# A graph network with an attention gate on one core: bias rows, reloads and an edge sort rearranged

## The chip, the cores and the metric

The kernel runs on one core of a Trainium2 chip. Five engines work side by side and are told apart as in the profile: PE (TensorE, with PEld for its weight loads), DVE (VectorE), ACT (ScalarE), POOL (GpSimd) and SP (SyncE, which here only issues transfers). The metric is the device time of one execution in microseconds (us), lower is better.

## The reference

Four pairs of layers, each added to a residual x of 3125 nodes by 256 features. The change touches the third pair and what prepares it. With N = 3125, 50000 edges for the graph layers and 32768 edges plus 3125 loops for the attention:

```python
x = x + _L2_gnn_ref(_layernorm(x), edge_index, W1l, b1, W1r, W2l, b2, W2r)   # two sums over the neighbours
x = x + _L2_ffn_ref(_layernorm(x)[None], W_gat, ..., edge_index)[0]
x = x + _L3_gnn_ref(_layernorm(x), W, b, edge_index)                        # (sum of xt[src]) / (deg + 1)

def _L2_ffn_ref(x, ...):                      # attention over the edges scores 4 experts a node
    h = (x_flat @ W_gat).reshape(M, HEADS, NUM_EXPERTS)
    e = leaky_relu(a_src[src] + a_dst[dst], 0.2)
    ee = exp(e - segment_max(e, dst)[dst])
    alpha = ee / (segment_sum(ee, dst)[dst] + 1e-16)
    agg = segment_sum(h[src] * alpha[:, :, None], dst) + b_gat
    scores = _layernorm(agg, ln_gamma, ln_beta).mean(heads)
    w, topk_i = softmax(top_k(scores, 2))
    for ei in range(4):
        hh = gelu(x @ W1[ei] + b1[ei])                    # 256 -> 512, all nodes
        out += where(topk_i == ei, w, 0).sum(-1) * (hh @ W2[ei] + b2[ei])    # 512 -> 256
    return out
```

## The kernel before

Nodes are cut into NT = 25 tiles of 125 rows. Work comes in phases; a phase is a block in which every engine has its own queue, and the next begins when all engines have left it. All matmuls touched here are float32.

**The dense sums** (`dense_sum`). The sum over neighbours is a product with a table of edge counts, read in 32 steps (`CELL_STEPS`, numbered 0 to 31; the last two belong to the short last chunk). In a step SP loads two uint16 tables, DVE adds them into float32 (L1054), PE multiplies. DVE adds for step k once PE has finished step k-2. Behind each addition DVE runs a piece of side work, `aside.on_vector(dve, k)`. After the steps 6, 11, 16, 21, 26 and 31 it also takes the sums of a chunk out of PSUM.

**The edge sort.** The attention needs its 35893 edges in order of target. They lie in TG = 281 columns of 128 lanes and are sorted by two digits, `DIGITS = (64, 50)`. A pass counts each digit value (`totals`, L311), takes prefix sums on PE (`prefix`), then numbers the edges (`place`): for each value a comparison (L344), a scan (L349) and a product (L354), in groups of 22 values (first pass) or 16 (second), each group closed by two halves of a reduction (L362). `place` and `totals` are generators, and every `yield` ends a step's piece. Then POOL sends the 281 columns with one indirect transfer each (`send`, L374). The first pass is numbered in the expert stage of the first pair (`NumberingInExperts`), the second in the sum L2g_sum1 (`NumberingInSum`, as side work). Its 281 sends are spread as `beside` work over the phases behind it: 72 in L2g_hidden, 36 in L2g_rows, 36 in L2g_own, and the remaining 137 at the head of the sum L2g_sum2.

**The reach of nodes** (`Reach`, side work of L2g_sum2). When all sends have landed, ACT loads the sorted edges (L502 to L507); at step `LANES_STEP` = 26 DVE finds each node's lane (`lanes_of`, L550 to L553), at step 27 it cuts the segments, POOL fetches 25 rows (L533), and behind the last step DVE counts in them where each node ends (`ends_of`, L582). Then follows the phase L2f_norm.

**The attention and the experts** (`attention_scores` with `DenseExperts`). In one phase PE and ACT run the four experts in 28 units (7 chunks of nodes for each expert): PE multiplies the hidden layer of unit g (L2242), then the outputs of unit g-1 (L2229), each tile of those opened by a bias matmul (L2227, one row of ones times one row of bias, float32); ACT applies Gelu (L2278) and copies outputs out of PSUM (L2255, L2261). Outputs of experts 0 and 3 are kept in the arena, those of 1 and 2 are stored to DRAM by ACT in pairs of tiles (L2265). Beside that POOL gathers the rows of the 281 edge columns in eight batches (L2386), DVE turns each batch into sums, and ACT computes its exponentials (L2414) behind the unit that `EXPS_AT = (7, 10, 14, 17, 21, 24, 26)` gives, the eighth batch after all experts. At the end come a chain between DVE, PE and ACT and 25 gathers on POOL. The phase L2f_gat_norm (`finish`) normalizes the scores and picks experts; in it SP loads three parameter rows and then the two stored experts (L2306). In the phase L3g_norm SP loads `wk` and `row_bias` (L1108, L1110), DVE waits for both, then goes through the nodes in 7 quads of 4 tiles: it adds the four experts times their gates (L2319), takes statistics, normalizes, and PE transposes and multiplies.

## Time and profile before

| | us |
|---|---|
| median of 3 runs (4955.69 to 4968.41) | 4962.27 |
| the profiled execution | 4972.14 |
| its span in the trace | 4970.3 |

Times in the trace are microseconds from the start of the span. The second pair's sum L2g_sum1 lies at 2646 to 2921, L2g_sum2 at 3129 to 3437, the attention with the experts at 3476 to 3964, its normalization at 3964 to 3991 and L3g_norm at 3991 to 4108. PE is busy for 3482.4 us of the span (70%), POOL for 2532.3 (51%), DVE for 1924.0 (39%), ACT for 672.5 (14%). In the rows a line such as L2319 is a line of the kernel above, an arrow in brackets says how long the engine had been idle and what ended that.

### The profile page before, as it was taken

Reading aid. Unit: us, or ns where it says so; the run is one execution under the profiler, and the core shown is the slowest. Engines: PE = TensorE matmul, PEld = TensorE weight load, DVE = VectorE, ACT = ScalarE, POOL = GpSimd, SP = SyncE. Lnnn points to the kernel's source line nnn. Section 1 sums busy time; section 2 is a strip of 40 time slices with the busy share of each in tenths; the row PEclk is TensorE's granted clock in tenths of the full one; section 3 lists DMA queues with packets and bytes.
Section 4 is the critical chain, followed back from the end, with each engine's and each line's share of the span. In section 5 each row is a group of like instructions: output and inputs, shape, how many; then the busy total and the mean of one; then the engine's idle time right before and its main releaser. Section 6 shows DMA issues by size and latency. Waiting matters only on the chain. (4 is left out here: it accounts for less than half of the span.)

```text
span 4970.3 us, 42300 instructions
## 1 busy us (share of the span) xinstructions
PE 3482.4 (70%) x15088; PEld 2432.4 (49%) x15088; DVE 1924.0 (39%) x3567; ACT 672.5 (14%) x1217; POOL 2532.3 (51%) x1927
## 2 busy tenths in 40 slices
PE   3534000897989629589898988896999429954990
PEld 3423000444434517478664446786555227854780
DVE  8967000232333576410486741334011263330006
ACT  0000000002444303100121000000222100001230
POOL 2887887666666565467620036783777300013005
PEclk9999999998999759799999999997999769977995
DMA  8223553552122249444104410442121014405663
GB/s 328 1 18 96 119 136 69 159 150 36 1 18 7 29 111 222 122 157 145 42 1 144 146 43 10 156 146 62 32 61 40 20 48 165 145 29 150 213 211 92
DMA packets 419812, 482.11 MB, mean 97 GB/s; under 512 B 230005, under 2 KB 353251, under 8 KB 408766
## 3 DMA queue, kind: packets, MB, share of 16 engines
q1 hardware_dynamic: 207518, 338.43, 20.8%
q0 software_dynamic: 170368, 33.97, 9.5%
q10 hardware_dynamic: 41760, 107.53, 5.7%
q8 instruction: 101, 1.65, 0.1%
q14 instruction: 65, 0.53, 0.0%
HBM read 343.21 MB, written 136.23 MB: 96 GB/s over the span
## 5 line engine op out<-in xcount | busy, mean ns | idle before, releaser
L374 POOL DMA_INDIRECT attention_edges_by_digit<-arena x562 | 615.6, 1095 | 631.4 <-SPq L141 411.5
L734 POOL DMA_INDIRECT edge_weights<-arena x392 | 656.2, 1674 | 370.2 <-DMA edge_weights<-arena 207.6
L734 POOL DMA_INDIRECT edge_counts<-arena x392 | 631.0, 1610 | 224.9 <-issue 135.5
L1054 DVE TENSOR_TENSOR arena<-arena 128x2500 f32<-128x2500 uint16 (+2 forms) x128 | 346.0, 2703 | 593.7 <-PE L0g_sum_sum L989 182.3
L989 PE MATMUL L0g_sum_sum<-arena 125*128 125x500 f32 (+1 forms) x700 | 266.4, 542 | 417.1 <-DVE arena L1054 417.1
L1417 PE MATMUL L0g_mlp_out<-arena 128*128 128x500 f32 (+1 forms) x1008 | 384.8, 545 | 55.7 <-DVE arena L1371 43.3
L989 PEld LDWEIGHTS L0g_sum_sum<-arena 125*128 125x128 f32 x700 | 125.3, 191 | 553.7 <-DVE arena L1054 417.2
L1852 POOL DMA_INDIRECT arena<-results_by_expert,arena x100 | 132.0, 1320 | 418.0 <-issue 411.8
L2386 POOL DMA_INDIRECT arena<-gat_src_rows,arena x282 | 271.4, 962 | 139.8 <-issue 139.8
L1417 PEld LDWEIGHTS L0g_mlp_out<-arena 128*128 128x128 f32 x1008 | 182.2, 192 | 258.3 <-issue 245.7
L993 PE MATMUL L2g_sum_sum<-arena 125*125 125x256 f32 x1250 | 275.0, 384 | 25.4 <-DVE arena L1054 25.4
L993 PE MATMUL L3g_sum_sum<-arena 125*125 125x256 f32 x1250 | 273.0, 382 | 10.2 <-DVE arena L1054 10.2
L993 PE MATMUL L1g_sum_sum<-arena 125*125 125x256 f32 x1250 | 272.8, 382 | 10.3 <-DMA arena<-edge_weights 10.3
L989 PE MATMUL L2g_sum_sum<-arena 125*128 125x500 f32 (+1 forms) x700 | 265.0, 541 | 9.9 <-DVE arena L1054 9.9
L993 PEld LDWEIGHTS L2g_sum_sum<-arena 125*125 125x125 f32 x1250 | 237.9, 190 | 62.6 <-DVE arena L1054 26.2
L993 PEld LDWEIGHTS L3g_sum_sum<-arena 125*125 125x125 f32 x1250 | 236.7, 189 | 46.5 <-DVE arena L1054 10.6
L993 PEld LDWEIGHTS L1g_sum_sum<-arena 125*125 125x125 f32 x1250 | 236.6, 189 | 46.5 <-DMA arena<-edge_weights 10.7
L1617 POOL IOTA arena<- 1x30 int32 (+1 forms) x2 | 0.3, 154 | 485.1 <-ACTq L141 480.2
L819 DVE TENSOR_TENSOR arena<-equal_t,arena 128x2048 bf16<-128x2048 f32 x98 | 224.0, 2285 | 5.9 <-DVE arena L837 4.9
L2229 PE MATMUL L2f_gat_sums_out<-arena 128*125 128x256 f32 x800 | 199.9, 392 | 0.0
L989 PEld LDWEIGHTS L2g_sum_sum<-arena 125*128 125x128 f32 x700 | 125.5, 191 | 148.7 <-issue 138.6
L2242 PE MATMUL L2f_gat_sums_hidden<-arena 128*128 128x500 f32 (+1 forms) x448 | 175.4, 545 | 3.2 <-DMA arena<-in_L_ffn_W 3.2
(432 smaller groups left out, 5176.4 us busy)
## 6 DMA issues: line engine op xcount, KB each, us to landing
arena<-edge_counts SPq DMA_DIRECT2D x240, 625.0 KB, 5.0
arena<-in_L_ffn_w SPq DMA_DIRECT2D x84, 512.0 KB, 4.5
edge_weights<-arena ACTq DMA_DIRECT2D x25, 1562.5 KB, 5.4
edge_counts<-arena ACTq DMA_DIRECT2D x24, 1562.5 KB, 34.5
arena<-edge_weights SPq DMA_DIRECT2D x30, 1250.0 KB, 5.5
arena<-in_L_ffn_expert_w SPq DMA_DIRECT2D x90, 256.0 KB, 3.3
arena<-rows_by_expert SPq DMA_DIRECT2D x70, 256.0 KB, 3.7
results_by_expert<-arena ACTq DMA_DIRECT2D x70, 256.0 KB, 4.4
```

Of the source, the lines that this page charges most:

```text
L374: pool.indirect_dma_start(table, bass.IndirectOffsetOnAxis(ap=self.slot[k][:, t:t + 1].bitcast(U32), axis=0), self.rec[k][:, t:t + 1], Non ...
L734: pool.indirect_dma_start(self.tables[k], bass.IndirectOffsetOnAxis(ap=self.idx[:, t:t + 1].bitcast(U32), axis=0), self.val[:, t:t + 1], N ...
L819: tt(eq[:, h, 0:WIN * WIN * LANES].rearrange("p (t f) -> p t f", t=WIN), across(ps_t[:, h, :], WIN), over(edges.idx_f[:, w * WIN:w * WIN + ...
L989: last = pe.matmul(ps[:, h, m, 0:cols], rows[:, s, m * LANES:(m + 1) * LANES], now[0:P, at:at + cols], start=start, stop=stop)
L993: last = pe.matmul(ps[0:P, h, j, 0:D], now[0:P, at + j * P:at + (j + 1) * P], rows[:, s, :], start=start, stop=stop)
L1054: dve.tensor_tensor(cells[:, k % n_f, 0:w], raw[:, k % n_raw, 0, 0:w], raw[:, k % n_raw, 1, 0:w], ALU.add).then_inc(converted, 1)
L1417: last = pe.matmul(ps[:, fo, 0:cols], w[:, k, fo * LANES:(fo + 1) * LANES], rhs[:, k, at:at + cols], start=(i == 0), stop=(i == len(parts) ...
L1617: pool.iota(index_i, pattern=[[1, tiles]], base=0, channel_multiplier=0).then_inc(set_, 1)
L1852: pool.indirect_dma_start(self.rows[:, t % RING, i, :], None, self.table, bass.IndirectOffsetOnAxis(ap=self.slots[:, i, t:t + 1].bitcast(U ...
L2229: last = pe.matmul(out, self.h[:, g % 2, m, j * P:(j + 1) * P], self.w2[x % 2][:, m, :], start=False, stop=(m == self.m - 1))
L2242: last = pe.matmul(self.ps_h[:, u % 4, 0:cols], self.w1[x % 2][:, k, m * LANES:(m + 1) * LANES], self.yt[:, k, at:at + cols], start=(k == ...
L2386: pool.indirect_dma_start(to, None, table, bass.IndirectOffsetOnAxis(ap=at.bitcast(U32), axis=0))\
```

## The change

- **Bias rows.** The four experts' output biases are loaded once, three times over (L2216 of the changed kernel); DVE splits them into three bfloat16 rows whose sum is the float32 bias (`on_vector`, 12 instructions of 3 x 1024 and one memset), and the bias matmul becomes one of three bfloat16 rows. PE waits once for `rows_ready`.
- **Kept experts.** Experts 0 and 1 stay in the arena, 2 and 3 are stored. The table of stored rows is laid out by partition (`"(p t) d"` for `"(t p) d"`), so that a pair of tiles is 2 KB in a row and the reload 25.6 KB in a row. The reload is issued by ACT, at the head of the normalization.
- **Parameters.** The attention's three parameter rows, `wk` and `row_bias` are loaded by SP at the head of the attention phase; L3g_norm waits for none of them. The normalization's buffers lie where the first experts' weights were.
- **Adding.** The gated sum adds both kept experts for all 25 tiles first (`add_inside`, 50 instructions), and in each quad only the two reloaded ones.
- **Digits.** `DIGITS = (80, 40)`. In the second pass both halves of a group's reduction run in one piece (`split` is false). `prefix` moves from step 7 to step 5, and POOL sends 36 columns in L2g_sum1 already, which leaves 101 for L2g_sum2.
- **Reach.** `LANES_STEP` 26 becomes 21, and the three parts of `ends_of` run at the steps 29, 30 and 31 instead of behind the sum.
- **Exponentials.** `EXPS_AT` becomes (5, 9, 12, 16, 19, 23, 25, 26): all eight lie between units.

```diff
-DIGITS = (64, 50)
+DIGITS = (80, 40)
...
             for half in (slice(0, TG // 2), slice(TG // 2, TG)):
-                yield
+                if split or half.start == 0:
+                    yield
                 st.done(st.eng.tensor_reduce(to[:, half], self.hot[:, 0:m, half].rearrange("p b i -> p i b"), AX.X, ALU.add))
...
-        if step == len(CELL_STEPS):
-            for i in range(3):
+        for i in range(3):
+            if step == ENDS_STEP + i:
                 self.ends_of(dve, st, i)
...
-FOLD_STEP, LANES_STEP = 2, 26
+FOLD_STEP, LANES_STEP, ENDS_STEP = 2, 21, 29
...
+        if gated:
+            combine.add_inside(dve)
         for q, (first, n) in enumerate(quads()):
...
+        self.b2 = a.take(self.e * D // 2, rows=3).bitcast(BF16)
+        self.rows_of_ones = a.take(P + 3, rows=3).bitcast(BF16)[:, 0:P]
+        spare = kept[self.inside[-1]].rearrange("p t d -> p (t d)")
...
-        return self.table[i * N:(i + 1) * N, :].rearrange("(t p) d -> p t d", p=P)
+        return self.table[i * N:(i + 1) * N, :].rearrange("(p t) d -> p t d", p=P)
...
+    def on_vector(self, dve, st):
+        st.done(dve.memset(self.rows_of_ones, 1.0))
+        dve.wait_ge(self.rows_loaded, 16)
+        for i in range(3):
+            mine = self.c["ident"][0:3, i:i + 1]
+            st.then(dve.tensor_copy(self.short, self.rest))
+            st.then(dve.tensor_copy(self.part, self.short))
+            if i == 0:
+                st.done(dve.tensor_scalar_mul(self.dealt, self.part, mine))
+            else:
+                st.done(dve.scalar_tensor_tensor(self.dealt, self.part, mine, self.dealt, ALU.mult, ALU.add))
+            if i < 2:
+                st.done(dve.tensor_tensor(self.rest, self.rest, self.part, ALU.subtract))
+            st.all()
+        st.then(dve.tensor_copy(self.b2, self.dealt))
+        dve.sem_inc(self.rows_ready, 1)
...
+            if g == 0:
+                pe.wait_ge(self.rows_ready, 1)
...
-                pe.matmul(out, self.ones[self.row(x), 0:P], self.b2[self.row(x), :], start=True, stop=False)
+                pe.matmul(out, self.rows_of_ones, self.b2[:, x * D:(x + 1) * D], start=True, stop=False)
...
-EXPS_AT = (7, 10, 14, 17, 21, 24, 26)
+EXPS_AT = (5, 9, 12, 16, 19, 23, 25, 26)
...
             @block.scalar
             def _(act):
+                gated.load(act)
                 act.wait_ge(asked, 1)
...
         dense_sum(nc, "L2g_sum1", c, Arena(arena, TMP_AT, ROW_AT), adjacent, y, features=agg_t, scale=inv_row,
-                  aside=NumberingInSum(order, 1, 0, 7, 3))
+                  beside=(order, 1, 36),
+                  aside=NumberingInSum(order, 1, 0, 5, 3))
...
-        kept = [y, None, None, a.take(NT, D, rows=P)]
+        wk = a.take(2, D)
+        kept = [y, a.take(NT, D, rows=P), None, None]
...
-                   product=(wk, w["L3_gnn_W"], (row_bias, w["L3_gnn_b"]), acc))
+                   product=(wk, None, (row_bias, None), acc))
```

Where instructions stand now, at two places. First DVE's queue at the end of L2g_sum2; L1054 (L1055 in the changed kernel) is the addition of two tables for a step, L550 the lane search, L582 (L583) the counting of ends, the last rows belong to the next phase. Before:

```order
L1054 TENSOR_TENSOR arena<-arena 128x2500 x2
L1054 TENSOR_TENSOR arena<-arena 128x1625
L1054 TENSOR_TENSOR arena<-arena 128x1500
L1038 SCALAR_TENSOR_TENSOR arena<-L2g_sum_sum,inverse_degree,arena 125x256 x4
L1042 BN_STATS row_stats<-arena 125x6 x4
L1038 SCALAR_TENSOR_TENSOR arena<-L2g_sum_sum,inverse_degree,arena 125x256
L1042 BN_STATS row_stats<-arena 125x6
L582 TENSOR_SCALAR arena<-arena,nodes_reach 125x281 x25
L587 SCALAR_TENSOR_TENSOR arena<-arena 125x25
```

In the changed kernel:

```order
L583 TENSOR_SCALAR arena<-arena,nodes_reach 125x281 x9
L1055 TENSOR_TENSOR arena<-arena 128x1625
L583 TENSOR_SCALAR arena<-arena,nodes_reach 125x281 x9
L1055 TENSOR_TENSOR arena<-arena 128x1500
L1039 SCALAR_TENSOR_TENSOR arena<-L2g_sum_sum,inverse_degree,arena 125x256 x4
L1043 BN_STATS row_stats<-arena 125x6 x4
L583 TENSOR_SCALAR arena<-arena,nodes_reach 125x281 x7
L588 SCALAR_TENSOR_TENSOR arena<-arena 125x25
```

The 25 counts stood behind everything and now stand in three parts between the last additions, ahead of the sum's last tile.

Second SP's queue from the end of the attention (L2381) to the first load of the next sum (L968). Before:

```order
L2381 DMA attention_sums<-arena 128x384
L141 UNCONDITIONAL_BRANCH
L2542 UNCONDITIONAL_BRANCH
L2545 DMA arena<-in_L_ffn_b_gat 125x16
L2545 DMA arena<-in_L_ffn_ln_gamma 125x16
L2545 DMA arena<-in_L_ffn_ln_beta 125x16
L2306 DMA arena<-results_by_expert 125x25x256 x2
L141 UNCONDITIONAL_BRANCH
L1101 UNCONDITIONAL_BRANCH
L1108 DMA arena<-in_L_gnn_W 128x2x256
L1110 DMA row_bias<-in_L_gnn_b 125x256
```

and in the changed kernel ACT's, from its last store of an expert's rows to the square roots of the scores' normalization (L2615):

```order
L2289 DMA results_by_expert<-arena 125x256
L2461 ACT_TABLE_LOAD
L2461 ACTIVATE arena<-arena 20x256
L2463 ACTIVATE arena<-arena 128x40
L141 UNCONDITIONAL_BRANCH
L2611 UNCONDITIONAL_BRANCH
L2330 DMA arena<-results_by_expert 125x6400 x2
L2615 ACT_TABLE_LOAD
L2615 ACTIVATE arena<-arena 125x25
```

Every load has left SP's queue here; the two of the experts' rows stand at the head of ACT's normalization (L2330), now 125 x 6400, and nothing stands ahead of DVE's additions in L3g_norm.

## Rows read from the trace of the kernel before

**Rows 1.** Stretches: busy us (xinstructions) PE, PEld, DVE, ACT, POOL; granted clock, DMA share, GB/s

```profile
3132.00:3360.00 228.00, 227.81 (x1045) 197.87 (x1046) 87.06 (x72) 0.00 (x0) 183.27 (x132) 0.99 0.46 159
...
4024.00:4108.00 84.00, 41.76 (x150) 32.13 (x150) 75.30 (x233) 8.50 (x21) 0.00 (x0) 0.69 0.00 1
```

**Rows 2.** Timeline of DVE in L2g_sum1: start, us, engine, line, instruction, idle before

```profile
2777.06 2.76 DVE L1054 TENSOR_TENSOR arena<-arena 128x2500 f32<-128x2500 uint16 x1 [0.94 <-PE L2g_sum_sum L989]
...
2780.91 4.78 DVE L362 TENSOR_REDUCE arena<-arena 128x141 f32<-128x2256 f32 x1
...
2905.78 9.46 DVE L362 TENSOR_REDUCE arena<-arena 128x140 f32<-128x2240 f32 x2
...
2920.33 0.48 DVE L1030 TENSOR_TENSOR arena<-L2g_sum_sum,arena 128x125 f32<-128x125 f32 x2
```

**Rows 3.** Timeline of L2g_sum2 on POOL, DVE and ACT's queue

```profile
3124.10 0.95 POOL L374 DMA_INDIRECT attention_edges_by_digit<-arena  x1 [4.24 <-issue]
...
3307.43 2.76 DVE L1054 TENSOR_TENSOR arena<-arena 128x2500 f32<-128x2500 uint16 x1 [5.87 <-PE L2g_sum_sum L993]
...
3359.36 0.58 ACTq L502 DMA_DIRECT2D attention_lanes_first<-attention_edges_by_digit  x1
...
3370.29 3.49 DVE L550 TENSOR_TENSOR arena<-arena,nodes_reach 125x3200 f32<-125x3200 f32 x1 [14.05 <-DMA arena<-attention_lanes_first]
...
3378.10 3.72 POOL L533 DMA_INDIRECT arena<-attention_edges_by_digit,arena  x1 [20.11 <-DVEq L554]
...
3409.54 1.72 DVE L1054 TENSOR_TENSOR arena<-arena 128x1500 f32<-128x1500 uint16 x1 [6.73 <-PE L2g_sum_sum L993]
...
3420.78 0.43 DVE L1042 BATCH_NORM_STATS2 row_stats<-arena 125x6 f32<-125x256 f32 x1
...
3438.17 0.20 DVE L1234 TENSOR_TENSOR arena<-row_stats 125x25 f32<-125x25 f32 x1 [0.91 <-PEq L141]
```

**Rows 4.** Timeline of the experts and the attention, POOL, PE, DVE and ACT

```profile
3477.01 0.98 POOL L2386 DMA_INDIRECT arena<-gat_src_rows,arena  x1 [54.11 <-issue]
...
3495.58 0.69 PE L2227 MATMUL L2f_gat_sums_out<-row_bias,ones 1*125 1x256 f32 x2
...
3496.20 2.00 PE L2229 MATMUL L2f_gat_sums_out<-arena 128*125 128x256 f32 x8
...
3498.13 0.69 PE L2227 MATMUL L2f_gat_sums_out<-row_bias,ones 1*125 1x256 f32 x2
...
3575.56 0.33 DVE L2477 TENSOR_SCALAR arena<-arena 128x320 f32<-128x320 f32 x1
...
3870.22 0.95 POOL L2386 DMA_INDIRECT arena<-gat_src_rows,arena  x1 [0.30 <-issue]
...
3914.18 0.41 ACT L2424 ACTIVATE arena<-arena 20x256 f32<-20x256 f32 x1 [6.78 <-DVEq L2503]
```

**Rows 5.** Timeline of PE early on, from bfloat16 to float32 matmuls

```profile
38.29 0.25 PE L799 MATMUL equal_sums<-arena 128*128 128x5 bf16 x4
38.40 1.09 PE L781 MATMUL equal_t<-ident,arena 128*128 128x128 f32 x4
```

**Rows 6.** Timeline from the attention's end to the first addition, DVE and SP's queue

```profile
3965.27 25.26 SPq L2306 DMA_DIRECT2D arena<-results_by_expert  x2
...
3969.54 0.58 DVE L2558 TENSOR_TENSOR arena<-arena 125x400 f32<-125x400 f32 x1 [3.31 <-DMA arena<-in_L_ffn_ln_beta]
...
3991.02 25.80 SPq L1108 DMA_DIRECT2D arena<-in_L_gnn_W  x1
...
4024.75 6.42 DVE L2319 SCALAR_TENSOR_TENSOR arena<-arena,gat_picks 125x256 f32<-125x256 f32 x16 [42.67 <-DMA row_bias<-in_L_gnn_b]
```

**Rows 7.** Stretches: the reload of 125 rows, then tables of 128 rows; columns as rows 1

```profile
4000.00:4010.00 10.00, 0.00 (x0) 0.00 (x0) 0.00 (x0) 0.00 (x0) 0.00 (x0) 0.50 0.34 121
...
4110.00:4140.00 30.00, 22.79 (x92) 19.37 (x93) 10.52 (x4) 0.00 (x0) 0.00 (x0) 0.78 0.65 255
```

**Rows 8.** DVE's groups by form: count, busy us, mean ns of one, idle before

```profile
L354 DVE TENSOR_TENSOR arena<-arena 128x281 f32<-128x281 f32 x114 | 48.3, 429 | 0.0
```

## What the change should do to the time

> **What bounds the kernel now.** I read the share of each engine first (table above), then the timeline stage by stage. PE is busy 70% of the span. In the sums it has no gaps (227.81 of 228 us, [rows 1]), so an edit pays only at the ends of a sum or where PE waits. What the reader is to see in four places:
>
> In L2g_sum1 the numbering has more pieces than steps. Its last reductions run after the steps are over [rows 2], and the sum's last copies stand behind them: PE was done at 2914.1, DVE copies at 2920.33.
>
> In L2g_sum2 POOL first sends 137 columns (one in 228/132 = 1.7 us, [rows 1], from 3124.10, [rows 3]). The lanes come late: DVE idles 14.05 us at step 26, and only then can POOL fetch [rows 3]. After the sum DVE still counts; its last statistics are at 3420.78, the next phase starts at 3438.17.
>
> In the experts PE repeats every 2.55 us (3495.58 to 3498.13), of which the bias pair is 0.62 (3495.58 to 3496.20) [rows 4]. POOL gathers from 3477.01 to 3871.17. ACT's last exponential for the softmax scale is at 3914.18 [rows 4].
>
> From 3982 to 4024.75 DVE idles 42.67 us for the last of four transfers on SP [rows 6], and then L3g_norm is bound by DVE: 75.30 us busy of 84 [rows 1].
>
> The working is against the profiled execution, 4972.14 (span 4970.3, 1.8 us around it). The median is 4962.27, or 9.9 lower.
>
> **The change, part by part.**
>
> *L2g_sum1: -3.8.* Second pass 40 values instead of 50, three groups instead of four, 27 pieces become 18, from step 6 on, so it is over by step 24 and nothing stands before the last copies. But in two steps both halves of a reduction (4.78 + 4.73, [rows 2]) stand in one piece, with the addition (2.76) and the start of the next group (about 2.8): 15.1 us where a step is 8.4 us of PE. PE has one step in hand and a little, so it stalls about 1 us each, 2.1 together. End 2914.1 + 2.1 + 0.8 = 2917.0 against 2920.8. Ends: no stall, -6; 3 us a stall, 0. The 36 sends that POOL now makes here last 36 x 1.7 = 61 us, from about 2855, and end with the sum; if they are late they only push the same queue's next work.
>
> *L2g_sum2: -31.8.* 101 sends from 3124.1 at 1.69 end at 3295 instead of 3356. ACT's first load was issued 3.4 us behind the last send and DVE went on 10.9 us after that issue (3359.36, 3370.29, [rows 3]): the lanes are there at 3309.4. At step 21 the addition starts at 3307.43, its end and a chunk's sums bring DVE to 3313, so the wait of 14.05 is gone with 3.6 us to spare. The lane search, 7.4 us, ends at 3320.5, then the next addition ends at 3323.5, where PE wants it at 3324.7. That is the tightest place: what is late by over 1.2 us stalls PE one for one. The 25 fetches take about 1.8 us each (the first, 3.72 [rows 3], is one of four long ones, the others 1.2 and 0.3 to the next), 45 us, until 3366; the counts at step 29 (about 3376) find them landed. The additions of the steps 21 and 26 are 43.2 us apart in the timeline, 8.6 a step; at that pace the last addition would be at 3393.8 without the wait, and it was at 3409.54 [rows 3]: 15.7 us. From there the sum's own work took 11.7 us (to 3421.2, [rows 3]) and 0.9 to the phase; the 16.1 us that remain to 3438.17 were the counts, now three pieces of 4 us in steps of 8.6 with additions of 2.76 or less: hidden, at nothing. If the cover failed, up to 4 us each. 15.7 + 16.1 = 31.8; ends -36 (some idle at the head too) and -20.
>
> *Attention and experts: -26.4.* A float32 bias pair costs 0.62. Its bfloat16 successor is one matmul over the same 256 columns. Below it lies 256 / 2.4 GHz = 0.11, above it half the pair, 0.31; four bfloat16 matmuls and the turn to float32 start within 0.11 us of each other [rows 5], which speaks for the low end: 0.15. Over 100 tiles PE would gain 47 us (31 to 51). But POOL's 281 gathers are unchanged and span 394 us, to 3871.17 [rows 4], landed by about 3873.3. The eighth batch's exponential now stands *ahead* of the last unit's Gelu, so nothing of ACT's end can come before it: DVE's part 2.1 (3875.4), the exponential and two table loads 2.9, Gelu 1.1, then five tiles out of PSUM at 2 us each with the copies: the scale's exponential at about 3888, where it was 3914.18. That is -26.4; the other 20 us are time in which PE waits. In the seven other exponentials ACT gets there early: the first is ready at 3575.56 [rows 4], its new place comes at about 3562. All seven hold PE up by some 19 us, and it still comes to the last one 9.5 us before the batch. So PE's gain may be 9.5 us smaller without harm; at 0.31 a tile (16 us less) the term is -20. DVE's 12 preparing instructions, some 11 us, end at about 3494, PE asks at 3495.58: no wait, at most a few us. What comes behind (25 gathers and the scale) moves along unchanged.
>
> *Normalization, reload, L3g_norm: -29.* Let S = 3963.94 be the start of the normalization. First addition at S+60.8, end of L3g_norm at S+143.5. Now the 3.31 us for the parameters are gone [rows 6], DVE is through at about S+15.7 and adds kept experts, 50 x 6.42/16 = 20.1 us, to S+35.8, then the first reloaded one for four tiles, S+37.4 (landed at about S+27). The second reloaded one decides. Before, the two took 25.3 + 25.8 us of queue time [rows 6] at a flat share of 0.34, 121 GB/s [rows 7]; loads of 128 rows reach 0.65 and 255 GB/s [rows 7]. A busy engine moves 121/(16 x 0.34) = 22.2 GB/s in the first and 255/(16 x 0.65) = 24.5 in the second: it isn't the short rows that hold the reload, but how few engines are at it, and the new reload again has 125 rows. So long rows give between nothing (S+54) and 10% (S+49); I take S+52. Then DVE has left 82.7 - 20.1 - 1.6 = 61 us, and PE's last tile 1.5: S+114.5 against S+143.5. Ends: -24 and -33.
>
> The Trainium skill, page "DMA: Bandwidth & Descriptors", section "Why a DMA increments its semaphore by 16 and not by 1", says that a transfer is dealt to the largest number of engines up to 16 that divides the slowest dimension on both sides. For 125 rows that makes 5 of 16, a share of 0.31, beside the measured 0.34. By it the layout alone can't speed the reload.
>
> *First pass: +2.* 80 values instead of 64, sixteen instructions of 0.43 us [rows 8] more in the counting, 6.9 us, which stand beside POOL's sends; 16 x 3 more in the numbering, spread over steps of the experts with one more merge. Between 0 and 5; I take 2, as most lies beside PE and POOL.
>
> Sum: -3.8 - 31.8 - 26.4 - 29 + 2 = -89. 4972.1 - 89 = 4883 for a profiled execution, **4873** as a median.
>
> **The rivals.** (a) *The layout does speed the reload*, because it was short pieces of 1 KB that kept it at 121 GB/s. At twice the rate the second expert is there before DVE wants it, S+37.4, and 14.6 us more go: 4858. For it: 255 GB/s elsewhere. Against it: the flat share, and nearly the same rate per busy engine. (b) *Side work in L2g_sum2 or ACT's early exponentials cost 15 to 25 us*: the lanes miss step 21, where DVE would wait and PE with it, or PE's waits exceed the 9.5 us in hand. Against it stand margins of 1.2 and 3.6 us, which are small: 4893. (c) *Slower than before*: turning PE from float32 to bfloat16 and back in every tile costs what [rows 5] doesn't show. PE then pays for it 100 times. It has 9.5 us in hand, so the attention's gain of 26.4 is used up at 0.15 + 0.36 = 0.51 us a tile, and all 89 us at 0.15 + 0.98 = 1.13 us a tile; the kernel would be slower from there, 4974 at 1.25 us. [Rows 5] shows at most 0.11 for such a turn. (d) *The bias rows pay in full*, 47 us instead of 26.4, which needs POOL's gathers to run faster once PE's reads are fewer: 4853. They are bound by POOL's own issue, so it is unlikely.
>
> **How the numbers follow.** Forecast 0.62 (4864 to 4882 with its own ends); (a) 0.15, 4858; (b) 0.18, 4893; (c) 0.01, 4974 and more; (d) 0.04, 4853. The range takes in (a) and most of (b): 4852 to 4895. A measurement of this kernel tells 0.3%, 15 us, from no change. All cases but (c) are faster by far more; with the unforeseen: faster 0.97, within 0.3% 0.015, slower 0.015.
>
> **What would show it.** In the changed profile: the two long reductions back to back with a gap of PE near 1 us behind each in L2g_sum1; no wait ahead of the lane search, and a last addition at most 12 us before the sum ends; bias matmuls with a cadence of 2.1 us a tile, PE gaps at the exponentials, POOL's gathers as long as before and the scale's exponential 17 us behind the last landing; during the reload a share near 0.34, and DVE idle some 15 us in the first quad on the stored experts. A share of 0.6 there would make (a) right, DVE idle on the lanes or PE gaps over 20 us in all in the experts (b). It is wrong if PE's time per tile doesn't fall, or if one of the four stages moves by less than half its term.

## The result, and the profile after

| | before | changed |
|---|---|---|
| median, us | 4963.9 (4 runs, 4955.69 to 4968.41) | 4879.1 (4 runs, 4877.12 to 4880.1) |
| ratio, 95% interval | 1 | 0.9831 [0.9813, 0.9848] |
| span of the profiled execution | 4970.3 | 4877.7 |

The medians are 84.8 us apart, the two profiled spans 92.6. The forecast took 89 us off the median of 4962.27 and came to 4873, with a range of 4852 to 4895.

To see where that comes from, the span is cut at events that both profiles have: the first table load of each sum on SP, the first matmul of L2g_hidden, DVE's first instruction of L2f_norm and of the scores' normalization, the experts' first matmul, the exponential of the scale on ACT, and PE's first transposes in L3f_norm. The table gives the time from one event to the next.

| stretch, us | before | changed | difference | forecast |
|---|---|---|---|---|
| start to L2g_sum1 | 2640.1 | 2643.3 | +3.2 | +2 |
| L2g_sum1 | 286.6 | 283.5 | -3.1 | -3.8 |
| hidden, rows, own | 196.4 | 194.8 | -1.6 | 0 |
| L2g_sum2 | 315.1 | 283.3 | -31.8 | -31.8 |
| L2f_norm | 41.0 | 41.1 | +0.1 | 0 |
| experts to the scale's exponential | 435.0 | 411.2 | -23.8 | -26.4 |
| 25 gathers | 49.8 | 49.7 | -0.1 | 0 |
| normalization, adding, L3g_norm | 144.8 | 113.9 | -30.9 | -29 |
| L3g_sum | 286.3 | 286.3 | 0 | 0 |
| the rest, untouched | 575.2 | 570.6 | -4.6 | 0 |

The stretches that the change touches give -86.4, and without the first one -89.6. In the other twelve profiles below, the first stretch lies between 2641.4 and 2652.5 and the last between 572.5 and 576.6 with the same instructions in them, so neither the +3.2 nor the -4.6 is a reading of the change.

First L2g_sum1, PE and DVE; they answer to [rows 2]. A row of PE gives in brackets what it had idled.

```profile
2772.83 59.01 PE L990 MATMUL L2g_sum_sum<-arena 125*128 125x500 f32 x140 [0.90 <-DVE arena L1055]
2833.30 86.95 PE L990 MATMUL L2g_sum_sum<-arena 125*128 125x500 f32 x280 [1.46 <-DVE arena L1055]
...
2920.29 0.48 DVE L1031 TENSOR_TENSOR arena<-L2g_sum_sum,arena 128x125 f32<-128x125 f32 x2 [8.19 <-PE L2g_sum_sum L990]
```

The two heavy pieces stall PE by 0.90 and 1.46 us, where 2.1 us together were forecast, and the last copies now wait for PE alone.

L2g_sum2 on DVE, which answers to [rows 3]:

```profile
3306.60 2.76 DVE L1055 TENSOR_TENSOR arena<-arena 128x2500 f32<-128x2500 uint16 x1 [5.87 <-PE L2g_sum_sum L994]
...
3312.16 3.47 DVE L551 TENSOR_TENSOR arena<-arena,nodes_reach 125x3200 f32<-125x3200 f32 x1
...
3319.80 2.77 DVE L1055 TENSOR_TENSOR arena<-arena 128x2500 f32<-128x2500 uint16 x1 [0.21 <-DVE arena L554]
...
3392.96 1.72 DVE L1055 TENSOR_TENSOR arena<-arena 128x1500 f32<-128x1500 uint16 x1 [2.94 <-PE L2g_sum_sum L994]
...
3404.92 0.20 DVE L1233 TENSOR_TENSOR arena<-row_stats 125x25 f32<-125x25 f32 x1 [0.32 <-PEq L141]
```

The lane search has no wait in front of it, and the addition behind it ends at 3322.6. From the last addition to the next phase it is 12.0 us, which were 28.6 (3409.54 to 3438.17 in [rows 3]). Not all of the old tail was counting. The first of the 25 counts in the kernel before:

```profile
3425.62 0.51 DVE L582 TENSOR_SCALAR_CACHE_REDUCE arena<-arena,nodes_reach 125x281 f32<-125x281 f32 x1 [4.41 <-DMA arena<-attention_edges_by_digit,arena]
```

DVE waited 4.41 us for POOL's fetches before it could count.

The experts on PE and ACT, which answer to [rows 4]:

```profile
3446.04 15.94 PE L2266 MATMUL L2f_gat_sums_hidden<-arena 128*128 128x500 f32 x32 [3.33 <-DMA arena<-in_L_ffn_W]
...
3546.65 0.47 PE L2251 MATMUL L2f_gat_sums_out<-arena 3*125 3x256 bf16 x1 [5.99 <-ACT arena L2279]
3547.05 3.78 PE L2253 MATMUL L2f_gat_sums_out<-arena 128*125 128x256 f32 x8
...
3746.13 0.32 PE L2251 MATMUL L2f_gat_sums_out<-arena 3*125 3x256 bf16 x1 [3.43 <-ACT arena L2285]
...
3829.42 0.32 PE L2251 MATMUL L2f_gat_sums_out<-arena 3*125 3x256 bf16 x1
3829.67 2.00 PE L2253 MATMUL L2f_gat_sums_out<-arena 128*125 128x256 f32 x8
3831.60 0.32 PE L2251 MATMUL L2f_gat_sums_out<-arena 3*125 3x256 bf16 x1
...
3846.19 3.45 PE L2253 MATMUL L2f_gat_sums_out<-arena 128*125 128x256 f32 x8
...
3842.88 0.31 ACT L2451 ACTIVATE arena<-arena 128x128 f32<-128x128 f32 x1 [4.83 <-DVEq L2516]
...
3855.97 1.28 ACT L2461 ACT_TABLE_LOAD   x1 [3.59 <-DMA results_by_expert<-arena]
3857.27 0.41 ACT L2461 ACTIVATE arena<-arena 20x256 f32<-20x256 f32 x1
```

A tile takes 2.18 us (3829.42 to 3831.60), of which the bias is 0.25. PE has gaps of 6.0 and 3.4 us where ACT stood in an exponential ahead of its batch. Behind the first gap, and again at the last tiles, the eight matmuls of a tile take 3.78 and 3.45 us for 2.00: the granted clock is 0.71 from 3546.04 to 3558.04 and 0.63 from 3847.04 to 3851.04. And there is a wait that the forecast didn't have: ACT idles 3.59 us on its own last stores before the scale's exponential.

From the normalization on, ACT's queue, DVE and a stretch of the reload (columns as in rows 1), answering to [rows 6, 7]:

```profile
3906.95 0.67 ACTq L2330 DMA_DIRECT2D arena<-results_by_expert  x2
...
3922.29 21.59 DVE L2343 SCALAR_TENSOR_TENSOR arena<-arena,gat_picks 125x256 f32<-125x256 f32 x54 [0.56 <-PEq L141]
...
3957.38 1.67 DVE L2343 SCALAR_TENSOR_TENSOR arena<-arena,gat_picks 125x256 f32<-125x256 f32 x4 [13.50 <-DMA arena<-results_by_expert]
```

```profile
3920.00:3930.00 10.00, 0.00 (x0) 0.00 (x0) 9.09 (x26) 1.47 (x2) 0.00 (x0) 0.50 0.30 131
```

DVE starts 15.3 us after the start S of the normalization (S+15.7 forecast), adds 54 tiles, and waits 13.5 us for the second stored expert, which is there at S+50.4 (S+52 forecast). The share of the DMA engines is 0.30 in this stretch of the reload. The parameters loaded ahead, the kept experts added first and the move of the reload from SP to ACT were not run one by one; that DVE no longer starts behind the 42.67 us of [rows 6] is read from these rows.

### The profile page after: what moved, and what is told of

Its sections match the earlier page's. It is cut to its first block and busy times, and to the rows that moved or that the text cites. A ratio compares the mean times of both kernels' runs of the same rounds, so it can differ in the third digit from the quotient of the medians.

```text
span 4877.7 us, 42137 instructions
## 1 busy us (share of the span) xinstructions
PE 3445.7 (71%) x14988; PEld 2415.1 (50%) x14988; DVE 1947.9 (40%) x3610; ACT 674.2 (14%) x1219; POOL 2536.6 (52%) x1927
## 5 line engine op out<-in xcount | busy, mean ns | idle before, releaser
L1055 DVE TENSOR_TENSOR arena<-arena 128x2500 f32<-128x2500 uint16 (+2 forms) x128 | 346.2, 2704 | 595.7 <-PE L0g_sum_sum L990 182.5
L990 PE MATMUL L2g_sum_sum<-arena 125*128 125x500 f32 (+1 forms) x700 | 265.6, 541 | 12.3 <-DVE arena L1055 12.3
```

The costliest lines, as they stand in the source:

```text
L990: last = pe.matmul(ps[:, h, m, 0:cols], rows[:, s, m * LANES:(m + 1) * LANES], now[0:P, at:at + cols], start=start, stop=stop)
L1055: dve.tensor_tensor(cells[:, k % n_f, 0:w], raw[:, k % n_raw, 0, 0:w], raw[:, k % n_raw, 1, 0:w], ALU.add).then_inc(converted, 1)
```

## The experiments

Each is an edit of the changed kernel and is told by its stretches, with the cuts of the table above. The kernel before ran at 4964 to 4976 us on the chips of these runs, so whole times are not compared with each other, only stretches. Stretches without an edit in them agreed within 2.7 us in all of them, but for three: the start and the rest, named above, and L2f_norm, of which more below. The experts' stage is 409.2 to 411.8 us long in the seven profiles that have the changed kernel's code there (the changed kernel, e1, e2, e3, e8, e9 and e12), so a difference near 2 us in it can be scatter.

### The reload: pieces, rows, engines, queues

e1: only the layout of the stored table goes back.

```diff
-        return self.table[i * N:(i + 1) * N, :].rearrange("(p t) d -> p t d", p=P)
+        return self.table[i * N:(i + 1) * N, :].rearrange("(t p) d -> p t d", p=P)
```

> The changed kernel with only the table of stored rows laid out as before ((t p) d), so that the reload is again made of 1 KB pieces on 125 rows. In the changed kernel the second stored expert landed 50.4 us after the normalization began (share 0.31, 135 GB/s), and DVE waited 13.5 us for it. Theory A, the number of rows decides how many DMA engines take part, the length of a piece only how fast each of them is: the share stays near 0.34, the rate falls to 121 GB/s, the wait grows to 17 to 18 us, the kernel loses 4 us. Theory B, the pieces of 1 KB were themselves what held the reload: the loss is larger than 10 us. Theory C, layout is irrelevant: no loss.

ACT's queue (both issues, then the second of them alone), DVE's first addition, and a stretch of the reload of e1:

```profile
3912.54 23.98 ACTq L2330 DMA_DIRECT2D arena<-results_by_expert  x2
3912.85 23.67 ACTq L2330 DMA_DIRECT2D arena<-results_by_expert  x1
...
3947.32 22.78 DVE L2343 SCALAR_TENSOR_TENSOR arena<-arena,gat_picks 125x256 f32<-125x256 f32 x57 [0.56 <-PEq L141]
```

```profile
3920.00:3930.00 10.00, 0.00 (x0) 0.00 (x0) 0.00 (x0) 0.00 (x0) 0.00 (x0) 0.50 0.34 121
```

The rate is as theory A has it, 121 GB/s at a share of 0.34, and the stretch grows by 6.5 us (113.9 to 120.3). But the loss comes another way than any theory said: with 1 KB pieces the two issues hold ACT's queue for 24 us instead of 0.67, the normalization's square root stands behind them, and DVE's first addition comes 34.8 us after the start instead of 15.3. Nearly all of it is the second issue, 23.67 us; the first took 0.28. When DVE has added the kept experts the second stored one has landed, and there is no wait left. What the long rows bring is above all that ACT, which has work of its own in that phase, can issue the reload.

e2: each expert is reloaded by 120 and 5 rows.

```diff
-            eng.dma_start(home, self.experts.rows_of(x)).then_inc(sem, 16)
+            for r in (slice(0, 120), slice(120, P)):
+                eng.dma_start(home[r], self.experts.rows_of(x)[r]).then_inc(sem, 16)
...
-                dve.wait_ge(sem, 16)
+                dve.wait_ge(sem, 32)
```

> The changed kernel with each stored expert reloaded by two transfers, 120 rows and 5 rows, instead of one of 125. Theory A (a transfer is dealt to the largest number of engines up to 16 that divides its rows, 15 for 120 and 5 for 125): the share during the reload rises to about 0.9, the rate to 350 to 400 GB/s, both experts have landed within 20 us, DVE's wait of 13.5 us is gone and the kernel is 13 us faster, 4866. Theory B (something else caps the reload, its queue, the DRAM side or the SBUF side): share near 0.31, wait 13 us, 4879.

e3: the same with the layout of e1.

> The split of e2 with the 1 KB pieces of e1. Theory A: 15 engines at 22 GB/s each, about 330 GB/s, both experts land within 22 us, and the wait is gone as in e2, so that the layout of the table would have been of no account. Theory B: as e1, a wait of 17 us.

e12: 100 and 25 rows instead of 120 and 5.

> The changed kernel with each stored expert reloaded by 100 and 25 rows, 10 and 5 engines by the same reckoning, where e2 had 120 and 5 (share 0.93, 192 GB/s, DVE waiting 1.6 us). Theory A (the reload has a cap near 192 GB/s that does not depend on the number of engines): share near 0.63 with the 100 rows, still about 190 GB/s, the stretch from the normalization to the next sum near 103 us, as e2's 102.7. Theory B (what an engine moves falls with the number at work in proportion to its queue's turn, so that fewer engines are proportionally slower): 130 to 150 GB/s, the wait 8 us or more, the stretch 110 us or more.

A stretch of the reload in e2, then in e12, then in e3:

```profile
3930.00:3938.00 8.00, 0.00 (x0) 0.00 (x0) 8.00 (x21) 0.00 (x0) 0.00 (x0) 0.50 0.90 195
```

```profile
3930.00:3938.00 8.00, 0.00 (x0) 0.00 (x0) 8.00 (x21) 0.00 (x0) 0.00 (x0) 0.50 0.60 147
```

```profile
3920.00:3930.00 10.00, 0.00 (x0) 0.00 (x0) 0.00 (x0) 0.00 (x0) 0.00 (x0) 0.50 1.06 150
```

The number of rows does set the share: 0.30 with 125, 0.60 with 100, 0.90 with 120. That is as the Trainium skill says (page "DMA: Bandwidth & Descriptors", section "Why a DMA increments its semaphore by 16 and not by 1": the largest count up to 16 that divides the rows), for 5, 10 and 15 engines of 16. The rate doesn't follow: 131, 147 and 195 GB/s. An engine moves less the more of them are at it, 27, 15 and 14 GB/s (the rate over 16 times the share, which is a rough measure: in e3 the share passes 1). So e2 gains 11.2 us (102.7 for 113.9, DVE still waits 1.57), not 13.5. e12 gains 5.4 (108.4, wait 7.8) and comes nearer to its theory B: 147 GB/s lie inside it, the wait and the stretch just short of its 8 and 110. Timed, e2 has 0.9781 [0.9762, 0.9801] and e12 0.9810 [0.9789, 0.9832] of the kernel before. In e3 the pieces of 1 KB hold ACT's queue even longer, 29.8 us for its four transfers, the first addition comes at 40.5 us, and the stretch is 126.1, longer than with 125 rows: my "the layout would have been of no account" fell for the reason of e1.

### The experts: bias rows and places of the exponentials

e4: the float32 bias row and matmul again, no work on DVE ahead.

```diff
...
-                pe.matmul(out, self.rows_of_ones, self.b2[:, x * D:(x + 1) * D], start=True, stop=False)
+                pe.matmul(out, self.c["ones"][self.row(x), 0:P], self.b2[self.row(x), :], start=True, stop=False)
```

> The changed kernel with the experts' output biases as before: one float32 row, loaded with each expert, and a float32 matmul (no preparing work on DVE). A tile costs PE 2.55 us again instead of 2.18. Theory A (PE had only the 11 us it now idles in hand, the rest of its 37 us counted): the stage from the first expert's matmul to the exponential of the scale grows from 411 to about 437 us, +26. Theory B (POOL's gathers set the end of the stage in either case): +10 us at most.

e7: no bias matmul at all.

```diff
-                pe.matmul(out, self.rows_of_ones, self.b2[:, x * D:(x + 1) * D], start=True, stop=False)
...
-                    last = pe.matmul(out, self.h[:, g % 2, m, j * P:(j + 1) * P], self.w2[x % 2][:, m, :], start=False,
+                    last = pe.matmul(out, self.h[:, g % 2, m, j * P:(j + 1) * P], self.w2[x % 2][:, m, :], start=(m == 0),
```

> The changed kernel with the experts' output biases left out (no bias matmul at all; the preparing work and the loads stay). PE has 0.25 us a tile less, 25 us in all. Theory A (the gathers are the floor of the stage): the eighth exponential stays at 396.8 us after the first matmul, PE's idle time grows from 11 to over 30 us, the scale's exponential moves by 2 us at most. Theory B (PE bounds it still): it moves by 10 us or more.

e5: the exponentials at their old places.

```diff
-EXPS_AT = (5, 9, 12, 16, 19, 23, 25, 26)
+EXPS_AT = (7, 10, 14, 17, 21, 24, 26)
```

> The changed kernel with the old places of the exponentials (7, 10, 14, 17, 21, 24, 26, the eighth behind all experts), the bfloat16 bias rows kept. In the changed kernel PE idles 11 us of the stage, in single gaps of 6.0 and 3.4 us behind exponentials that came before their batch, and runs some microseconds of it at the low clock. The exponential of the scale stands 411.2 us after the experts' first matmul. Theory A (the early places themselves cost this, and the last batch is the floor): no gap of PE over 1 us, PE is through with its tiles before the eighth batch is there (396.8 us), and the scale's exponential comes 7 us behind it, at about 404, or 7 us earlier. Theory B (the eighth exponential in front of the last unit is what the change gains): it comes at 411 or later.

The scale's exponential of e4 (first matmul at 3449.78), the eighth and the scale's of e7 (first matmul at 3451.48), and the scale's of e5 (first matmul at 3446.23):

```profile
3879.70 0.41 ACT L2462 ACTIVATE arena<-arena 20x256 f32<-20x256 f32 x1
```

```profile
3848.33 0.31 ACT L2450 ACTIVATE arena<-arena 128x128 f32<-128x128 f32 x1 [11.39 <-DVEq L2515]
...
3862.17 0.41 ACT L2460 ACTIVATE arena<-arena 20x256 f32<-20x256 f32 x1
```

```profile
3852.00 0.41 ACT L2461 ACTIVATE arena<-arena 20x256 f32<-20x256 f32 x1 [6.71 <-DVEq L2541]
```

| us from the first matmul | float32 bias | bfloat16 rows | no bias |
|---|---|---|---|
| exponentials at the old places | 435.0 (before) | 405.8 (e5) | |
| at the new places | 429.9 (e4) | 411.2 (changed) | 410.7 (e7) |

Read across: with 37 us more of PE (100 tiles by 0.37) the stage is 18.7 us longer, with 25 us less it is 0.5 us shorter. The last batch is there at 396.8 us in the changed kernel and in e7 alike, and that is the floor, as forecast. e4 lies between its two theories: of the 37 us, half was hidden.

Read down: at the new places the stage is 5.1 us shorter where PE is the bound, although e4 has a wait of 2.72 us for its last stores that the kernel before hasn't (that one keeps expert 3 instead of 1). Where the gathers are the bound the stage is 5.4 us longer, because ACT then stands in an exponential while PE wants Gelu. That 5.4 is the largest reading of it. Beside e8, which has the changed kernel's code in this stage and ran on the chip of e5, it is 3.7 (409.5 for 405.8), and with the wait for stores out of the way on both sides it is 2.3, within the scatter (e6 with 406.2 for e10 with 403.9, both below). In e5 PE has no gap over 1 us up to its last tile, and the eighth exponential, behind all experts, is followed by the scale's in 7.0 us instead of 14.4. So the change's two edits of this stage pull against each other: the bias rows with the old places give 29.2 us, both edits together 23.8 (25.5 by e8's profile).

e6: the wait for the last stores moves behind ACT's last exponential.

```diff
         self.take(act, len(self.units) - 1)
+
+    def end_scalar(self, act):
         stores = len(self.out) * len(self.pairs)
         for h in range(2):
             act.wait_ge(self.stored[h], 16 * len(range(h, stores, 2)))
...
                 act.activation(share, share, ACT.Exp).then_inc(answered, 1)
+                experts.end_scalar(act)
```

> The changed kernel with ACT's wait for its last stores of expert rows moved from ahead of the scale's exponential to behind ACT's last exponential of the phase. In the changed kernel ACT idles 3.59 us there on the landing of results_by_expert; before, the last expert was kept and the last store lay 100 tiles back. Theory A: this wait is on the path, the scale's exponential comes 3.5 us earlier (407.7 instead of 411.2 after the first matmul), and so does the phase's end. Theory B: DVE or PE would have been late as well, under 1 us.

The scale's exponential of e6; its first matmul is at 3437.57:

```profile
3842.51 1.28 ACT L2463 ACT_TABLE_LOAD   x1 [0.33 <-ACT arena L2285]
3843.80 0.41 ACT L2463 ACTIVATE arena<-arena 20x256 f32<-20x256 f32 x1
```

It comes at 406.2, 5.0 us earlier than in the changed kernel, and the normalization 4.7 earlier. The wait was on the path, but it isn't worth all of the 5.0: at PE's last tiles the granted clock is 1.00 in e6 and was 0.63 in the changed kernel. The profile to compare with is e8's, from the same chip, with the clock at 1.00 there and a wait of 3.89 us:

```profile
3861.88 1.28 ACT L2463 ACT_TABLE_LOAD   x1 [3.89 <-DMA results_by_expert<-arena]
```

Its stage is 409.5 us, so e6 gains 3.2, where 3.5 were expected. The wait is a cost of the edit on kept experts: with experts 2 and 3 stored, the last tile's store has only just been issued when ACT begins to wait for it, where before the last 25 tiles weren't stored at all.

### L2g_sum2: the wait and the counts

e8: the counts go back behind the last statistics, the lane search stays at step 21.

```diff
-        for i in range(3):
-            if step == ENDS_STEP + i:
+        if step == len(CELL_STEPS):
+            for i in range(3):
                 self.ends_of(dve, st, i)
...
+            if aside is not None:
+                aside.on_vector(dve, len(CELL_STEPS))
```

> The changed kernel with the 25 counts of where nodes end again behind the sum's last statistics, the lane search left at step 21. Theory A (two separate gains, and the fetches are long done): the next phase starts 12.3 us later than in the changed kernel, the counts alone, 11.9 us and a few small operations; the steps before are unchanged. Theory B (the whole 16.1 us of the old tail belong to the counts' place): 16 us later.

e9: POOL's 36 columns of L2g_sum1 go back to L2g_sum2.

```diff
         dense_sum(nc, "L2g_sum1", c, Arena(arena, TMP_AT, ROW_AT), adjacent, y, features=agg_t, scale=inv_row,
-                  beside=(order, 1, 36),
                   aside=NumberingInSum(order, 1, 0, 5, 3))
```

> The changed kernel without the 36 columns that POOL sends in L2g_sum1, so that 137 stand at the head of L2g_sum2 again as before, while the lane search stays at step 21. Theory A (the 36 sends are what makes step 21 possible): the lanes are there 247 us after the sum's first table load, as before, DVE reaches the search at 190 us and waits 57 us, PE stalls about as long behind it, and the stage L2g_sum2 grows from 283.3 to about 339 us, 24 us over the kernel before. Theory B (PE has more steps in hand than I counted, or the sends end sooner without the numbering's data to wait for): less than 300 us.

DVE in e9, around the lane search:

```profile
3307.64 2.77 DVE L1055 TENSOR_TENSOR arena<-arena 128x2500 f32<-128x2500 uint16 x1 [5.87 <-PE L2g_sum_sum L994]
...
3360.23 3.49 DVE L551 TENSOR_TENSOR arena<-arena,nodes_reach 125x3200 f32<-125x3200 f32 x1 [46.95 <-DMA arena<-attention_lanes_first]
```

DVE and PE in e8, around the lane search:

```profile
3321.16 3.49 DVE L551 TENSOR_TENSOR arena<-arena,nodes_reach 125x3200 f32<-125x3200 f32 x1 [2.25 <-DMA arena<-attention_lanes_first]
...
3331.63 8.68 PE L994 MATMUL L2g_sum_sum<-arena 125*125 125x256 f32 x39 [1.21 <-DVE arena L1055]
```

e8's stage is 296.4 us, 13.1 over the changed kernel's 283.3. From the last addition to the next phase it is 24.12 us for 11.96, so 12.2 are the place of the counts (12.3 expected). The other 0.9 lie ahead of the counts: in this profile the lanes came late, DVE waited 2.25 us for them, and PE stalled 1.21. That leaves 19.6 of the 31.8 for the earlier lanes: the last addition comes 15.1 us sooner, and the 4.41 us of waiting for fetches are gone. e9's stage is 332.5, so 49.2 over the changed kernel and 17.4 over the kernel before: without the early sends the search at step 21 waits 46.95 us and PE with it. I had expected 57 and 339; the lanes came 237.6 us after the sum's start there, not 247. The 36 sends and the search at step 21 are one edit: the second without the first makes the kernel slower than it was in this stage. The numbering has to end early for the 36 sends to have something to send; no run sets the digits back.

### Three mends together, and two questions

e10: the edits of e2, e5 and e6 at once.

> The changed kernel with three mends at once: reload by 120 and 5 rows, the exponentials at their old places, ACT's wait for stores behind its last exponential. Theory A (they add where they don't touch the same wait): the scale's exponential at 405.8 us after the first matmul or up to 1.5 us earlier (from 411.2), the stretch from the normalization to the next sum 102.7 us (from 113.9), together 16.6 to 18 us less, a median of 4861 to 4863 on a chip where the changed kernel has 4879. Theory B (with the exponentials at their old places PE's last tiles are the end of the stage, and the stores' wait comes back as something else): 5 us less gain.

The scale's exponential of e10 (first matmul at 3449.18), and the additions:

```profile
3853.10 0.41 ACT L2464 ACTIVATE arena<-arena 20x256 f32<-20x256 f32 x1 [6.71 <-DVEq L2545]
```

```profile
3918.04 21.59 DVE L2346 SCALAR_TENSOR_TENSOR arena<-arena,gat_picks 125x256 f32<-125x256 f32 x54 [0.56 <-PEq L141]
...
3941.38 1.68 DVE L2346 SCALAR_TENSOR_TENSOR arena<-arena,gat_picks 125x256 f32<-125x256 f32 x4 [1.75 <-DMA arena<-results_by_expert]
```

The two stretches are 403.9 and 101.4 us, 19.7 us less than in the changed kernel, somewhat over the 16.6 to 18 expected. The gains of e5 and e6 don't add, 5.4 and 5.0 by themselves and 7.3 together: at the old places moving the wait for stores brings only 1.9 us, the eighth exponential coming at 398.7 us in e5 and at 396.9 here. Timed, it has 0.9789 [0.9775, 0.9802] of the kernel before, beside the changed kernel's 0.9831 [0.9813, 0.9848]. The two ratios are from different chips; their difference, 0.0042 or 21 us, fits the 19.7.

e11: on top of it, work for PE ahead of its first wait in L2f_norm, and SP reloads the second expert.

```diff
+            if product_table is not None:
+                for _ in range(14):
+                    pe.transpose(ps[:, 0, 0:LANES], c["ident"], c["ident"])
...
-    def load(self, eng):
-        for x, home, sem in self.loads:
+    def load(self, eng, which):
+        for x, home, sem in self.loads[which:which + 1]:
...
+            @block.sync
+            def _(sp):
+                gated.load(sp, 1)
...
-                gated.load(act)
+                gated.load(act, 0)
```

> The kernel of the three mends with two more edits in separate stages. First, 14 transposes of the identity stand ahead of PE's first wait in L2f_norm, in 3 to 4 us in which PE had idled; their result is overwritten. That stage took 41 us at a granted clock of 0.50 in six profiles and 28.3 to 28.8 us, with the clock back at 1.00 after 6 us, in four others, of kernels that don't differ there. Theory A (work in the gap keeps the clock up): 28 us. Theory B (it is decided otherwise): 41 us, or either. Second, the two stored experts are reloaded on two queues, ACT's and SP's, by 120 and 5 rows each. Theory A (192 GB/s at a share of 0.93 was a limit of one queue): above 300 GB/s and no wait. Theory B (a limit of the engines or the memory): 190 GB/s again, and the first expert lands later than with one queue, since both share it.

A stretch of e11's reload, and its first additions of reloaded experts:

```profile
3910.00:3920.00 10.00, 0.00 (x0) 0.00 (x0) 8.85 (x28) 1.51 (x2) 0.00 (x0) 0.50 0.92 192
```

```profile
3939.18 3.25 DVE L2349 SCALAR_TENSOR_TENSOR arena<-arena,gat_picks 125x256 f32<-125x256 f32 x8 [5.51 <-DMA arena<-results_by_expert]
```

Two queues move 192 GB/s as one does, so it is no limit of a queue; and since both experts share it from the start, the first comes later, DVE waits 5.5 us, and the stretch is 106.1 instead of 101.4. That is theory B. Whether the engines or the memory set these 192 GB/s is left open. Timed, e11 has 0.9786 [0.9772, 0.9799] of the kernel before, the same as e10. What became of L2f_norm stands in the last section.

## Why the prediction was right, step by step

**L2g_sum1, -3.8: right.** It was -3.1 here, and -1.5 to -3.3 in the other profiles with this code. The stalls were 2.36 us for 2.1. The sends ended with the sum and pushed nothing.

**L2g_sum2, -31.8: the sum right, its parts shifted.** It was -31.8. I gave 15.7 to the wait and 16.1 to the counts; measured are 19.6 for the earlier lanes and, by e8, 12.2 for the counts. In the old tail between the last statistics and the next phase not all was counting: for 4.41 us DVE waited there for the fetches, which were late because the lanes were. The step that failed is "the 16.1 us that remain to 3438.17 were the counts". The change makes both edits, so the sum holds whichever of them took the 4.41. It came to 15.1 for 15.7 ahead of the last addition and 16.7 for 16.1 behind it; that the two differences cancel is luck.

**Experts, -26.4: the floor right, two sizes off, one wait missed.** The eighth batch was forecast for 396.2 us behind the first matmul, and its exponential came at 396.8; e7 shows that PE no longer decides. The bias was sized at 0.15 us a tile and is 0.25, inside the bounds of 0.11 and 0.31: the 10 us that this takes from PE's gain cost nothing, since PE had it in hand. From there to the scale's exponential I had 12.6 us (3888 less 3875.4), and it was 14.4, of which 3.59 were the wait for stores that I hadn't seen: I had costed the kept experts as a matter of the reload alone and not asked what ACT does at its end. Two errors hide part of that. The terms that I listed, 2.9, 1.1 and five tiles at 2 us, add up to 14.0 and not to 12.6, so the term should have been -25. And the five tiles took 6.75 us (from the end of Gelu at 3845.63 to that of the last copy at 3852.38), not 10. So 3888 was near the 3890.4 that 411.2 us behind 3479.16 make partly by luck. And I took the early exponentials for the way the change gets to its floor, where e5 and e10 show that the stage is shorter without them, by 2.3 to 5.4 us. Of PE's waits I forecast 19 us and they are 11; that PE runs at a lower clock behind them I hadn't costed.

**Reload and L3g_norm, -29: right.** It was -30.9. The share stayed (0.30 for 0.34), the rate rose by a tenth, the second expert landed at S+50.4, and DVE idled 13.5 us. Rival (a), a reload at twice the rate, fell: longer pieces give 131 to 138 GB/s for 121. "How few engines are at it" was half of the reason: with three times the engines e2 has one and a half times the rate, so an engine's 22.2 GB/s were no constant. What I didn't see is what e1 showed, that long pieces also free the queue that issues them. I had read the 25.26 and 25.80 us of [rows 6] as the time of the transfers; they are also time in which SP's queue is held, and e1 pays it again in ACT's.

**First pass, +2: not to be read.** The stretch came out 3.2 us longer, in a scatter of 11.

**Rivals (b), (c), (d).** The margins of 1.2 and 3.6 us in L2g_sum2 held in this profile: the search had no wait. The addition behind it ended 0.9 us earlier than forecast, but the whole sum began 1.5 us earlier, so 0.5 of the 1.2 us were used. And they are as thin as (b) says: of the eleven other profiles with the early sends, five have a wait of 0.15 to 2.25 us ahead of the search, and in e8 PE stalled 1.21 us. A turn from float32 to bfloat16 and back costs nothing that shows: 0.25 us for the whole bias matmul. And the bias rows didn't pay in full.

The forecast of 4873 was the median less 89; measured were 84.8 between the medians. The edited stretches gave 86.4 in the profiles, 2.6 short. The experts' stage alone is 2.6 short, 1.2 more come from the start, which isn't to be read, and the reload gave 1.9 more than forecast.

## What to carry to other kernels

When an engine is made faster, look up which gate stands right behind it and rework the interleaving for the new bound: an order that helps where PE is the bound can cost time where the gathers are. A wait at the end of a phase, such as for one's own stores, is free only as long as the last store is old; an edit that moves the last store moves it onto the path. Two mends at one place need not add, so run them together too. And a transfer has three prices, read in three places: the share of engines that its rows allow, what an engine moves at that share, and how long its issue holds the queue.

## What the runs showed of the hardware

**The clock of a light phase goes either way.** L2f_norm has 25 tiles of transposes and narrow matmuls. In seven of the fourteen profiles (before, changed, e1, e2, e4, e7, e10) it took 41.0 to 41.5 us, with PE at a granted clock of 0.50; in e3, e5, e6, e8 and e9 28.3 to 28.8 us with the clock back at 1.00; in e11 and e12 37.7 and 37.8. A stretch in the middle of it, first in the changed kernel, then in e6, where 41 matmuls fit for 22:

```profile
3414.00:3418.00 4.00, 4.00 (x22) 4.00 (x21) 1.84 (x7) 1.15 (x2) 0.00 (x0) 0.50 0.09 12
```

```profile
3424.00:3428.00 4.00, 4.00 (x41) 4.00 (x39) 2.12 (x11) 1.87 (x4) 0.00 (x0) 1.00 0.19 24
```

PE is busy throughout in both. What it had idled ahead of the phase doesn't tell them apart: 4.92 us in the changed kernel and 4.9 in four of the five short ones, 17 us in e8, the fifth, and 21.56 in the kernel before, a long one. But for e11, nothing in the phase differs between them. This is worth 12.5 us, more than two of the prediction's five terms. It may be why runs of one kernel lie up to 16 us apart (e2: 4858.04 to 4874.04, where the fastest run has the highest mean granted clock, 0.918 for 0.914 to 0.916), though no stretch of the other runs is on record. In e11, with the 14 transposes ahead, the clock rose and fell again; the three stretches of 4, 2 and 4 us:

```profile
3412.00:3416.00 4.00, 4.00 (x30) 4.00 (x29) 1.79 (x9) 1.73 (x3) 0.00 (x0) 0.73 0.00 0
3415.00:3417.00 2.00, 2.00 (x22) 2.00 (x21) 1.49 (x7) 0.81 (x2) 0.00 (x0) 1.00 0.05 6
...
3424.00:3428.00 4.00, 4.00 (x21) 4.00 (x20) 1.74 (x7) 1.16 (x2) 0.00 (x0) 0.50 0.11 16
```

The 0.73 is a mean over a change from 0.50 to 1.00 inside the stretch. e12, which has no transposes ahead, did the same:

```profile
3414.00:3417.00 3.00, 3.00 (x17) 3.00 (x16) 2.02 (x7) 1.73 (x4) 0.00 (x0) 0.50 0.00 0
3418.00:3420.00 2.00, 2.00 (x21) 2.00 (x20) 1.49 (x7) 0.76 (x2) 0.00 (x0) 1.00 0.04 5
3421.00:3424.00 3.00, 3.00 (x17) 3.00 (x16) 1.65 (x6) 0.89 (x2) 0.00 (x0) 0.50 0.13 16
```

So the transposes show no effect. What decides the clock here is open.

**More engines, less from each.** For the same 6.4 MB from one table: share 0.30 and 131 GB/s, 0.60 and 147 (161 to 180 in other stretches of e12, at shares of 0.60 to 0.65), 0.90 and 195. Loads of 128 rows reached 255 GB/s at a share of 0.65 [rows 7].

**A second transfer of small pieces holds the issuer.** Two transfers of 3125 pieces of 1 KB held ACT's queue for 24 us, two of 125 pieces of 25.6 KB for 0.67 us. Of the 24 us, 23.67 were the second's; with no other transfer ahead, the first took 0.28. No run reloads with one small-piece transfer alone.
